# Attention's denominators taken as row sums of the exponentials, inverted in a 128x32 tile and transposed

### Which function is being tuned?

```python
Q = einsum('bthd,hd->bht', xh, Wq)      # H = 8 heads, d = 16
K = einsum('bthd,hd->bht', xh, Wk)
V = einsum('bthd,hde->bhte', xh, Wv)
A = -(Q[:, :, :, None] - K[:, :, None, :]) ** 2
P = softmax(A / d ** 0.5, axis=-1)      # exp(...) / sum over the keys s
O = einsum('bhts,bhse->bhte', P, V)
result = O.transpose(0, 2, 1, 3).reshape(B, T, E) @ Wm + input1
```

### Which lines change?

ScalarE's exponentials get an accumulator output: the sum of each row of 128 keys goes to one column of `den`, 32 columns for the 4 x 8 sequences and heads of a quad. VectorE inverts these 128x32 values into `rq`, TensorE transposes them into bank 1 (32x128), ScalarE copies them to `rden`, and the spreading products now read 32 rows instead of 128. The 16 products per sequence with `spread_sb`, and that tile itself, are gone, and bank 7 holds the numerators of all four sequences.

```diff
-        spread_sb = sb("spread_sb", [128, 8, 2 * HD])
...
-        rden = sb("rden", [128, T])
-        heads_sb = sb("heads_sb", [128, 4, T])
+        den = sb("den", [128, 2, 4 * NH])
+        rq = sb("rq", [128, 4 * NH])
+        rden = sb("rden", [4 * NH, T])
+        heads_sb = sb("heads_sb", [4 * NH, 4, T])
...
                     if k == 0:
-                        need(pe, s_num, 2 * q)
-                    if k == 3:
-                        need(pe, s_h1, q)
+                        need(pe, s_num, q)
...
                     for h in [*range(0, NH, 2), *range(1, NH, 2)]:
-                        bank, at = (1, 0) if k == 3 else (7, T + T * k)
-                        nc.tensor.matmul(ps[16 * (h - h % 2):16 * (h - h % 2) + 32, bank, at:at + T],
-                                         va[q % 2][:, k, h, :], pt[turned % 2][:, T * h:T * h + T],
-                                         start=(k in (0, 3) and h % 2 == 0), stop=(k == 3 and h % 2 == 1))
-                    for h in [*range(0, NH, 2), *range(1, NH, 2)]:
-                        m = nc.tensor.matmul(ps[16 * (h - h % 2):16 * (h - h % 2) + 32, 7, 0:T],
-                                             spread_sb[:, 2 * k + h % 2, :], pt[turned % 2][:, T * h:T * h + T],
-                                             start=False, stop=(k == 3 and h % 2 == 1))
+                        m = nc.tensor.matmul(ps[16 * (h - h % 2):16 * (h - h % 2) + 32, 7, T * k:T * k + T],
+                                             va[q % 2][:, k, h, :], pt[turned % 2][:, T * h:T * h + T],
+                                             start=(k == 0 and h % 2 == 0), stop=(k == 3 and h % 2 == 1))
                     m.then_inc(s_o, 1)
 
+            def turn_inverses(q):
+                pe.wait_ge(s_rq, q + 1)
+                need(pe, s_h1, q)
+                nc.tensor.transpose(ps[0:4 * NH, 1, 0:T], rq[:], eye_sb[:]).then_inc(s_rt, 1)
...
+                quad(turn_inverses, n, -3)
                 quad(turn_tokens, n, 8)
                 quad(spread, n, -5)
...
             def exponentials(n):
                 act.wait_ge(s_mn, n + 1)
+                need(act, s_rq, n // 4 - 1)
                 for h in range(NH):
                     v = sq[n % 3][:, T * h:T * h + T]
-                    m = nc.scalar.activation(v, v, ACT.Exp, bias=mn[:, n % 3, h:h + 1], scale=-1.0)
+                    m = nc.scalar.activation(v, v, ACT.Exp, bias=mn[:, n % 3, h:h + 1], scale=-1.0,
+                                             accum_out=den[:, n // 4 % 2, NH * (n % 4) + h:NH * (n % 4) + h + 1])
...
+            def inverses(q):
+                act.wait_ge(s_rt, q + 1)
+                need(act, s_bc, q)
+                nc.scalar.activation(rden[:], ps[0:4 * NH, 1, 0:T], ACT.Copy).then_inc(s_rden, 1)
+
             def numerators(q):
                 act.wait_ge(s_o, 4 * q + 4)
                 need(act, s_rp, q - 1)
-                nc.scalar.activation(ont[q % 2][:, 0:4 * T], ps[:, 7, :], ACT.Copy).then_inc(s_num, 1)
-                nc.scalar.activation(ont[q % 2][:, 4 * T:5 * T], ps[:, 1, 0:T], ACT.Copy).then_inc(s_num, 1)
+                nc.scalar.activation(ont[q % 2][:], ps[:, 7, :], ACT.Copy).then_inc(s_num, 1)
...
+                quad(inverses, n, -4)
                 quad(numerators, n, -4)
...
             def denominators(q):
-                dve.wait_ge(s_num, 2 * q + 1)
-                need(dve, s_bc, q)
-                V_.reciprocal(rden[:], ont[q % 2][:, 0:T]).then_inc(s_rden, 1)
+                dve.wait_ge(s_p, 4 * q + 4)
+                need(dve, s_rt, q)
+                V_.reciprocal(rq[:], den[:, q % 2, :]).then_inc(s_rq, 1)
...
+                quad(denominators, n, -3)
                 late(second_moments, n, -7, -1)
...
-                quad(denominators, n, -4)
```

More of the change, by code:

```diff
@@ L164, in tower @@
         xnt = [sb(f"xnt{k}", [128, 512]) for k in range(2)]
-        rden = sb("rden", [128, T])
-        heads_sb = sb("heads_sb", [128, 4, T])
+        den = sb("den", [128, 2, 4 * NH])
+        rq = sb("rq", [128, 4 * NH])
+        rden = sb("rden", [4 * NH, T])
+        heads_sb = sb("heads_sb", [4 * NH, 4, T])
         ybuf = sb("ybuf", [T, 4, T])
-        ont = [sb(f"ont{k}", [128, 5 * T]) for k in range(2)]
+        ont = [sb(f"ont{k}", [128, 4 * T]) for k in range(2)]
         x3t = sb("x3t", [128, 512])
@@ L290, in tower @@
         s_rden = sem("s_rden")
+        s_rq = sem("s_rq")
+        s_rt = sem("s_rt")
         s_bc = sem("s_bc")
@@ L650, in turn_and_attend @@
                     for h in [*range(0, NH, 2), *range(1, NH, 2)]:
-                        bank, at = (1, 0) if k == 3 else (7, T + T * k)
-                        nc.tensor.matmul(ps[16 * (h - h % 2):16 * (h - h % 2) + 32, bank, at:at + T],
-                                         va[q % 2][:, k, h, :], pt[turned % 2][:, T * h:T * h + T],
-                                         start=(k in (0, 3) and h % 2 == 0), stop=(k == 3 and h % 2 == 1))
-                    for h in [*range(0, NH, 2), *range(1, NH, 2)]:
-                        m = nc.tensor.matmul(ps[16 * (h - h % 2):16 * (h - h % 2) + 32, 7, 0:T],
-                                             spread_sb[:, 2 * k + h % 2, :], pt[turned % 2][:, T * h:T * h + T],
-                                             start=False, stop=(k == 3 and h % 2 == 1))
+                        m = nc.tensor.matmul(ps[16 * (h - h % 2):16 * (h - h % 2) + 32, 7, T * k:T * k + T],
+                                             va[q % 2][:, k, h, :], pt[turned % 2][:, T * h:T * h + T],
+                                             start=(k == 0 and h % 2 == 0), stop=(k == 3 and h % 2 == 1))
                     m.then_inc(s_o, 1)
+            def turn_inverses(q):
+                pe.wait_ge(s_rq, q + 1)
+                need(pe, s_h1, q)
+                nc.tensor.transpose(ps[0:4 * NH, 1, 0:T], rq[:], eye_sb[:]).then_inc(s_rt, 1)
             def spread(q):
                 pe.wait_ge(s_rden, q + 1)
-                pe.wait_ge(s_num, 2 * q + 2)
+                pe.wait_ge(s_num, q + 1)
                 for k in range(4):
@@ L673, in merge @@
                     c = slice(T * k, T * k + T)
-                    m = nc.tensor.matmul(ps[:, 1, c], ont[q % 2][:, T + T * k:2 * T + T * k], wm_sb[:], start=True, stop=True)
+                    m = nc.tensor.matmul(ps[:, 1, c], ont[q % 2][:, T * k:T * k + T], wm_sb[:], start=True, stop=True)
                 m.then_inc(s_rp, 1)
@@ L754, in experts_begin @@
                 pe.wait_ge(s_sq, NB)
-                pe.wait_ge(s_num, 2 * NQ)
+                pe.wait_ge(s_num, NQ)
             expert = {}
@@ L1036, in _ @@
             pool.memset(X[:, 0, 1:H + 1], X0)
-            pool.memset(spread_sb[:], 0.0)
             pool.memset(ones_f[:], 1.0).then_inc(s_init, 1)
             pool.wait_ge(s_init, 1)
-            for j in range(8):
-                pool.memset(spread_sb[:, j, j::8], 1.0)
             pool.memset(M[0:64, 0, 1:H + 1], NEG)
@@ L1066, in _ @@
             for k in range(4):
-                eye = eye_sb[:, 2 * k:2 * k + 1]
-                of_heads = bass.AP(tensor=eye.tensor, offset=eye.offset, ap=[eye.ap[0], [32, 4], [1, 2], [0, HD]])
-                m = pool.tensor_copy(heads_sb[:, k, :].rearrange("p (c j d) -> p c j d", j=2, d=HD), of_heads)
+                eye = eye_sb[0:4 * NH, NH * k:NH * k + 1]
+                of_heads = bass.AP(tensor=eye.tensor, offset=eye.offset, ap=[eye.ap[0], [1, NH], [0, HD]])
+                m = pool.tensor_copy(heads_sb[:, k, :].rearrange("p (h d) -> p h d", d=HD), of_heads)
             m.then_inc(s_consts, 1)
@@ L1365, in denominators @@
             def denominators(q):
-                dve.wait_ge(s_num, 2 * q + 1)
-                need(dve, s_bc, q)
-                V_.reciprocal(rden[:], ont[q % 2][:, 0:T]).then_inc(s_rden, 1)
+                dve.wait_ge(s_p, 4 * q + 4)
+                need(dve, s_rt, q)
+                V_.reciprocal(rq[:], den[:, q % 2, :]).then_inc(s_rq, 1)
             def normalise(q):
                 dve.wait_ge(s_bc, q + 1)
-                V_.tensor_tensor(ont[q % 2][:, T:5 * T], ont[q % 2][:, T:5 * T], ps[:, 1, :], ALU.mult).then_inc(s_on, 1)
+                V_.tensor_tensor(ont[q % 2][:], ont[q % 2][:], ps[:, 1, :], ALU.mult).then_inc(s_on, 1)
             def residual(q):
```

### What did one profiled run look like?

How to read it: one execution, slowest core, us unless ns; L and a number is a source line. 1 busy time by engine, 2 the same in 40 slices (tenths; PEclk the granted TensorE clock), 3 DMA queues, 4 the chain that set the end, 5 groups by cost and what they waited for, 6 DMA issues and landing times. The chain is left out here.

```text
span 714.7 us, 13536 instructions
## 1 busy us (share of the span) xinstructions
PE 376.5 (53%) x3107; PEld 307.2 (43%) x3108; DVE 496.1 (69%) x1773; ACT 372.9 (52%) x1106; POOL 228.4 (32%) x430
## 2 busy tenths in 40 slices
PE   0400000000000037777676887877799999999940
PEld 0300000000000025555554666766588888888840
DVE  2879999999991678998898778854434444444425
ACT  0435454545450149998796997543345445444510
POOL 1035454545451000000012444466633333333320
PEclk9999999999999998977977898999989999999985
DMA  4187604040407333232520100212221111111129
GB/s 102 48 190 176 150 1 96 1 96 1 95 0 157 97 104 103 76 104 78 166 51 23 32 32 27 61 58 61 68 62 50 46 42 47 40 41 43 46 61 293
DMA packets 112837, 54.03 MB, mean 76 GB/s; under 512 B 56732, under 2 KB 108572, under 8 KB 112691
## 3 DMA queue, kind: packets, MB, share of 16 engines
q1 hardware_dynamic: 106222, 44.53, 25.2%
q0 software_dynamic: 4320, 8.47, 3.6%
q10 hardware_dynamic: 2237, 0.38, 0.4%
HBM read 29.61 MB, written 24.19 MB: 75 GB/s over the span
## 5 line engine op out<-in xcount | busy, mean ns | idle before, releaser
L1078 POOL DMA_INDIRECT xd_dram<-pay,slot x64 | 61.9, 967 | 207.3 <-DVE pay L1436 184.9
L1099 POOL DMA_INDIRECT y_dram<-ybuf,dest x71 | 69.8, 984 | 123.0 <-DVE ybuf L1542 93.6
L1520 DVE TENSOR_TENSOR sq<-sq,ps 128x512 f32<-128x512 f32 x71 | 48.8, 687 | 72.4 <-PE ps L562 52.4
L596 PE MATMUL ps<-zdiag,ones_f 32*128 32x32 f32 x2 | 0.6, 406 | 181.3 <-DVE zdiag L1265 181.3
L1055 POOL TENSOR_TENSOR D<-D 128x128 f32<-128x128 f32 x130 | 56.2, 432 | 118.6 <-DVE D L1215 59.4
L981 ACT ACTIVATE sq<-ps 128x512 f32<-128x512 f32 x71 | 42.5, 599 | 88.7 <-PE ps L562 88.7
L743 PE MATMUL ps<-wdn,xnt 128*128 x568 | 77.6, 280 | 8.3 <-DVE ybuf L1542 6.8
L848 ACT ACTIVATE D<-D 64x2 f32<-64x2 f32 (+1 forms) x154 | 31.3, 204 | 94.6 <-DVE D L1197 78.5
L596 PEld LDWEIGHTS ps<-zdiag,ones_f 32*128 32x128 f32 x2 | 0.5, 308 | 181.4 <-DVE zdiag L1265 181.4
L933 ACT ACTIVATE sq<-sq,mn 128x128 f32<-128x128 f32 x256 | 78.2, 399 | 0.0
L743 PEld LDWEIGHTS ps<-wdn,xnt 128*128 128x128 f32 x568 | 70.0, 194 | 12.0 <-issue 12.0
(11 more groups left out here) (222 smaller groups left out, 1061.8 us busy)
## 6 DMA issues: line engine op xcount, KB each, us to landing
stage<-xd_dram SPq DMA_DIRECT2D x71, 65.0 KB
D<-th_dram SPq DMA_DIRECT2D x16, 208.0 KB, 3.8
g_dram<-D SPq DMA_DIRECT2D x14, 208.0 KB, 4.2
x_dram<-D SPq DMA_DIRECT2D x14, 208.0 KB, 4.4
h0q<-g_dram SPq DMA_DIRECT2D x8, 256.0 KB, 2.9
gb<-g_dram SPq DMA_DIRECT2D x8, 256.0 KB, 3.3
xf<-x_dram SPq DMA_DIRECT2D x8, 256.0 KB, 3.0
xb<-x_dram SPq DMA_DIRECT2D x8, 256.0 KB, 3.8
```

Of the source, the lines that this page charges most:

```text
L1078: pool.indirect_dma_start(xd_dram, bass.IndirectOffsetOnAxis(slot[:, q, j, k:k + 1], 0), pay[q % 3][:, k, j, :], None).then_inc(s_sc[2 * k ...
L1099: pool.indirect_dma_start(y_dram, bass.IndirectOffsetOnAxis(dest[:, c:c + 1], 0), yrow[c], None, bounds_check=2 * NB * T - 1, oob_is_err=F ...
L1520: V_.tensor_tensor(hid[c % 2], act_up[c % 2], ps[:, 4, :], ALU.mult).then_inc(s_hid, 1)
```

### How fast was the old version?

| | before |
|---|---|
| time, median of 3 runs | 717.09 us (713.87 to 718.06) |
| the profiled execution's own time | 716.57 us |
| its span in the trace | 714.7 us |
| mean granted TensorE clock | 0.935 |
| TensorE (PE) busy | 376.5 us, 53% |
| VectorE (DVE) busy | 496.1 us, 69% |
| ScalarE (ACT) busy | 372.9 us, 52% |
| GpSimd (POOL) busy | 228.4 us, 32% |

### What happened to the run time?

The edit cost 2.1% of the run time.

| | before | after |
|---|---|---|
| time, median | 715.8 us (713.6 to 718.1, 10 runs) | 731.15 us (724.8 to 733.4, 9 runs) |
| ratio to before | | 1.0208, interval 1.0179 to 1.0237 |
| profiled execution, its span | 716.57, 714.7 us | 732.15, 730.3 us |
| mean granted TensorE clock | 0.935 | 0.906 |
| TensorE busy | 376.5 us | 394.1 us |

The account below looks back on a forecast made before the run. No engine alone was taken to bound the attention, with VectorE and ScalarE busiest. 717 + 19 (sums on ScalarE) - 5 (removed products) - 2.5 (smaller inversion) = about 728 us, range 705 to 750.

Parts of the forecast that it names:

- 19 us of cost: Attention, ScalarE: of 29 us for writing the exponentials' sums, some 19 us stay after idle time swallows perhaps a third.
- 7.5 us of gains: Attention: 5 us from the removed constant-column products on TensorE and 2.5 us from the smaller inversion on VectorE.
- A sum costs a further small instruction with the usual overlap, 115 ns.: ScalarE, attention: each exponential's sum is written by a 210 ns instruction overlapping some 95 ns; 29 us in all.
- ScalarE's idle time swallows a third.: Attention: ScalarE's idle share, 0.9 us per sequence, absorbs perhaps a third of the sums' 29 us; some 19 us stay.
- The missing products give 5 us.: TensorE, attention: constant-column products, 0.8 us per sequence, go; a fifth counted since TensorE isn't fullest, 5 us in all.
- a clock already lowered, which works against its saving: TensorE, attention: it will idle more at an already lowered clock, working against the removed products' saving; no size given.
- The smaller inversion gives 2.5 us.: VectorE, attention: inversion shrinks from 128 to 32 columns, 948 to perhaps 350 ns, 8 times; half of 5 us on the path.
- The strongest way to the other side: Attention: sums under 30 ns fit ScalarE's idle time, step shortens some 0.3 us, about 707 us; faster by over 1% 0.24.

### Why was the prediction right in its sum and wrong in its terms?

The forecast was 728 us with 705 to 750, slower; measured were 731.15. Direction and main cause were right. That the number was so close was luck in part: the forecast had 19 us of cost less 7.5 us of gains, the runs show 10 to 12 us of cost, no gains, and 3 to 5 us of loss that the forecast did not have.

**The main cause: the exponentials' sums are read by instructions of their own on ScalarE.** Each of the 256 exponentials got a 195 ns read behind it, and from the first of eight heads to ScalarE's next work it takes 3.07 us where it took 2.34. Adding the sums alone to the kernel before, with nobody reading them, gave 725.75 us, 10.2 over before (ratio 1.0168); taking them alone out of the changed kernel gave 718.77, 12.4 less. That carries 10 to 12 of the 15.4 us. ScalarE was busy for 101.4 of the 120 us from 300 to 420 us before, and for 114.9 of them with the sums added.

- **"A sum costs a further small instruction with the usual overlap, 115 ns."** Right mechanism, somewhat too dear: the read lasts 195 ns, overlaps by about 100 ns on either side, and costs 92 ns from one exponential to the next (384 for 292), 23.5 us of ScalarE and not 29. Part of the error was a reading: the prediction took the exponentials to start 304 ns apart, by dividing 2.43 us by eight, but that time reaches to the end of the last one; they start 292 ns apart. The Trainium skill, "ScalarE: Activation LUTs", section "What ACT_TABLE_LOAD costs", has back-to-back ACTIVATEs overlap by about 93 ns. The exponentials in the trace before, 398 ns long and 292 apart, overlap by 106, somewhat more.
- **"ScalarE's idle time swallows a third."** It swallowed more than half: of 23.5 us of reads 10.2 came out with the sums alone. Both errors go the same way: where the prediction kept 19 us, 10 to 12 were measured.
- **"The missing products give 5 us."** This step failed. Removing the constant products alone gave 716.57 us against 715.58 (ratio 1.0014, 1.0000 to 1.0028): nothing. TensorE was not the fullest engine, and where the products were gone its clock sat at the lower level more of the time: its mean over the span was 0.909 to 0.925 in every run for 0.930 to 0.943, the transposes of the exponentials had a mean of 355 ns for 332 (their median went from 273 to 417), and TensorE's busy time over the whole span fell by 5.8 us where the products had been worth some 25. How much of the missing gain is the clock, and how much that nothing waited for these products, is not separated. The Trainium skill, "TensorE: Matmul & The Clock Gate", section "What's actually happening", says the throttled state is the default and activity releases it. The lower clock with fewer products agrees with it; with the values' products made twice in the changed kernel, the clock from 273 to 446 us rose only from 0.75 to 0.77. The prediction had named this in a clause ("a clock already lowered, which works against its saving") but gave it no price.
- **"The smaller inversion gives 2.5 us."** This step failed too. The reciprocal did shrink, 948 to 345 ns. But TensorE, which works in a fixed order, now waits for it (17.4 us in the attention). With the sums taken out, all that is left of the change costs 3.2 us over before and 2.2 over the removal of the products alone; no gain of the inversion can be seen.
- **The loss that the forecast did not have, 3 to 5 us, goes with a low clock and with that wait.** With each product with the values made twice, so that TensorE had as many products as before the change, the changed kernel took 728.62 us, not slower than 731.15. The products that make the differences, for which ScalarE waits, went from a median of 623 back to 492 ns, as before the change, and ScalarE's wait for them from 10.5 to 3.4 us. With the transpose of the inverses moved one sequence later as well it took 725.71 us, against 730.07 for the move without the doubled products, with intervals apart (1.0082 to 1.0146, 1.0170 to 1.0229 of the kernel before). Moving the transpose by itself removed the wait and no time. With both, the change costs 9.6 us over its kernel before (716.13), about what the sums cost alone.

The strongest way to the other side (a sum under 30 ns, about 707 us) did not come about on either count: the sum cost 92 ns, and even without the sums the kernel took 718.77 us.

What stays open: how much of the 3 to 5 us beside the reads is clock and how much the wait. That added work gains time by way of the clock is inferred from the shorter products; nothing here set the clock by itself. The granted clock is also lower in the changed kernel (0.68 to 0.79 from 300 to 420 us) than with the sums added to the old kernel (0.83 to 0.88), and doubling the products restored it only in part; why it did not come back fully was not tried.

### What carries over to other kernels?

A row sum "for free" from ScalarE's accumulator output is an instruction more for each activation: here it cost 92 ns for each (start to start, on rows of 128). Look at how full ScalarE is in that very stage, and expect the part that its idle time can't hold to come out. Taking 512 products from TensorE, which wasn't the fullest engine, gave nothing here, and its clock was lower for what was left; price removed products at the stage's end, not at their busy time. A step that hands a value from one in-order queue to another can make the reader wait where the value is just due. Moving it later took that wait away, but the time only fell (by 2.9 us) in the kernel with the doubled products; in the changed kernel the idle time moved to the next instruction.

### What did the hardware show that was not expected?

Adding work made a kernel faster: in the changed kernel with the transpose of the inverses one sequence later, 512 more products gave 725.71 us against 730.07. The 128x128 transposes of the exponentials have two durations, 272 and about 420 ns, and their median moved between them while their count stayed at 256: 273 ns with the constant products in place, even with ScalarE full of reads; 417 ns without those products; 330 ns in the changed kernel without the sums and 421 ns with them. With the values' products doubled it was still 417 ns, though the mean from 273 to 446 us fell from 377 to 363 ns. So the number of products alone doesn't set the level; what else does was not tried.
